# Four graph layers in one kernel: queries' rows stacked first, whole-row output products, finer waits

## The chip, the cores and the metric

The kernel runs on one core of a Trainium2 chip. The metric is the time of one execution in microseconds (us), measured on the device. Engines: PE (TensorE, matrix products), DVE (VectorE), ACT (ScalarE), POOL (GpSimd), SP (SyncE, which here only issues DMAs).

## What is computed

Eight graphs (B = 8) with 1024 nodes (N) and 256 features (D) pass through four attention layers. Cut to what matters:

```python
# layer 0: additive attention, leaky, masked
logits = q + swap(k); masked = leaky(logits + (1 - adj) * -1e9)
x = softmax(masked) @ proj + x
# layer 1: full attention with a mask, times Wc, layer norm
s = where(adj == 0, -1e18, (x Wq + bq)(x Wk + bk)^T / 16)
x = norm(x + (softmax(s) @ x) @ Wc)
# layer 2: 8 heads of 32, bias log(clip(adj))
x = norm(x + concat_h(softmax(q k^T / sqrt(32) + log adj) @ v) @ Wo + bo)
# layer 3: 8 heads of 32 on norm(x), weights times (0.25 + 0.75 adj), renormalized
h = x + concat_h(w @ v) @ Wo + bo
x = h + gelu(norm(h) @ Wf1 + bf1) @ Wf2 + bf2
```

## The kernel before

The nodes of a graph lie in T = 8 tiles of 128. The four layers of a graph are one loop body, `whole(b, final)`, written once for each engine; a loop runs it for graphs 0 to 6, and graph 7 follows as straight code. The order of instructions on each engine is written by hand, and counting semaphores tie the engines together. `lin_done` counts finished groups of PE's linear products, `act_emptied` and `dve_emptied` count groups that ACT or DVE have copied out of PSUM. The table `LINEAR` lists these groups in order, and `wait_emptied` turns a group's name into a count. PSUM has eight banks of 512 columns; `bank_of` and `bank_plan` say which group goes where, and a group waits until the previous user of its bank is emptied (`free_bank`).

**Layer 0.** For each tile t: DVE makes the masked row maximum (`masked_top`, L1344), ACT a slack term (`slack_of`, L1031), DVE the leaky value (`leaky`, L1360), ACT the exponential (`exp_of`, L1036). PE transposes the eight blocks of the probabilities (`attend`, L669), ACT copies them out (`copy_probs`, L975), PE multiplies them with the values (L680), and DVE takes the result into `y` (L1377). Tiles 0 and 1 of a graph, and the slack of tile 2, are made ahead, at the end of the graph before (`layer0_start`). PE begins a graph only when all four adds of the graph before (L1522, counted by `ff2_emptied`) are done.

**Layer 1.** PE transposes `y` (`turn`, L588), projects queries (`q1`, L617) and values (`v1`, L609), then makes scores (L860), transposes and values tile by tile. ACT and DVE empty the groups by turns (`empty_copy`, `empty`, L1397, L1400, L1403). PE waits for all of `y1_t` before `q1`, and for all of `v1` before the scores.

**Layers 2 and 3.** Queries and keys are split into a high and a low bf16 part (ACT L1102, DVE L1456, in the order of `PART_UNITS`: unit u is one half of q or k). SP copies these parts, six DMAs a head (L516), into stacks of 96 rows: `q_aug` (named region_q) and `k_aug` (region_k). POOL takes the difference of neighbouring key columns (`k_diff`, L1569), and from that PE makes the first tiles of maxima (L752), which DVE reduces (L1305, L1309). ACT copies ones next to the values (L1105). In layer 3, DVE makes masks from the exponentials of the adjacency (`make_mask3`, L1281; ACT L982), those of tiles 5, 6 and 7 between the units.

A head then goes tile by tile: scores on PE (L719, banks by `BANKS`), exponentials on ACT (L997, L1001), masks on DVE (L1295) or POOL (L1576), values on PE (L773, `values_at`), three tiles (`LAG`) behind the scores. ACT takes a head's sums and outputs to `o_raw` (`take_sums`, L1026), DMAs move them to `y_t` and `sums`, DVE inverts the sums (L1248), PE spreads them over rows (`spread`, L652), and DVE normalizes `y_t` (L1256). `spread(0)` covers the first four heads and stands in head 6, in front of tile 5's scores (`SPREAD_AT`).

**Output products** (`output_products`): for each pair of tiles, products with rows 0 to 127 (L631) and the 96 following ones (L633) of the output weights; the last head's 32 rows come apart, unnormalized with their sum (64 rows, L641). DVE adds them up (`add_products`, L1263, L1267, L1271), then statistics, POOL's rstd (L1586), and ACT's normalization (L1130), counted by `normal`. After layer 2's products PE also transposes the next graph's input (`x_t`, L588), makes its keys (L822) and projection (L831). Layer 3 ends with the turn of `h_t` (emptied by ACT L957 and DVE L1205), the feed-forward (L617 `ff1`, L609 `ff2`) and the last adds.

Of the kernel before, what the change touches and what calls it, by code (L numbers as in the profile page):

```python
# [25 lines left out]
P = 128  # L26
# [74 lines left out]
EARLY_EXPS = {2: {3: 0}, 3: {3: 1}, 4: {3: 2}, 5: {3: 3}, 6: {2: 4}}  # L101
# [11 lines left out]
    ("y1_t", range(4), "AD"), ("q1", range(4), "AD"), ("v1", range(4), "AD"),  # L113
# [9 lines left out]
    ("h_t", range(2), "AD"), ("ff1", range(6), "A"), ("h_t", range(2, 4), "AD"), ("ff1", range(6, 16), "A"),  # L123
# [19 lines left out]
def bank_of(name, i):  # L143
# [10 lines left out]
CONSTS = 12  # L154
# [6 lines left out]
DVE_STEPS = 133  # L161
DVE_STEPS_START = 10
# [9 lines left out]
def build(nc, a, out):  # L172
    B = out.shape[0]
    with ExitStack() as ctx:
# [53 lines left out]
        w_last = sb("w_last", [P, 2, D + 1])  # L228
# [203 lines left out]
        def _(sp):  # L432
# [37 lines left out]
            for i, name in enumerate(("L2_WoT", "L3_gnn_Wo")):  # L470
                for c in range(2):
                    load(w_last[2 * DK * c:2 * DK * c + DK, i, 0:D], a[name][D - DK:D, :])
# [12 lines left out]
            def graph(b, last):  # L485
# [13 lines left out]
                for layer in range(2):  # L499
# [59 lines left out]
        def _(pe):  # L559
# [20 lines left out]
            pe.wait_ge(setup_dve, 1 + 3 * C + C + 2)  # L580
            pe.wait_ge(const_made, CONSTS)
# [10 lines left out]
            def free_bank(name, i):  # L592
# [6 lines left out]
                pe.wait_ge(act_emptied, times(graph[0], N_ACT))  # L599
                pe.wait_ge(dve_emptied, times(graph[0], N_DVE))  # L600
# [21 lines left out]
            def output_products(b, layer, n):  # L622

                for i in range(4):
# [4 lines left out]
                    for j in range(2):  # L629
# [3 lines left out]
                        last = nc.tensor.matmul(ps[:, bank, j * D:(j + 1) * D], y_t[0:P - DK, 1, t * P:(t + 1) * P],  # L633
                                                w["o" + n][0:P - DK, 1, :], start=False, stop=True)
# [3 lines left out]
                    rows_in = slice(2 * DK * half, 2 * DK * (half + 1))  # L638
# [1050 lines left out]
```

## Time and profile before

| | |
|---|---|
| time, median of 3 runs | 4217.92 us (4214.86 to 4220.95) |
| the profiled execution | 4217.17 us |
| its span | 4215.4 us |
| mean granted clock | 0.983 of full speed |
| PE busy | 4005.1 us, 95% of the span |
| DVE, ACT, POOL busy | 69%, 52%, 43% |
| one graph (first transposes at 1614.48 and 2136.11 us) | 521.63 us |

A row of a timeline gives the start in us, the duration, the engine, the line and operation, the written and read tensors, and how many instructions were joined (x8). In brackets stands the idle time of the engine ahead of it and what ended that. All rows below are of this execution; those with times between 1613 and 2078 us belong to the fourth graph of eight, counted from 0 as graph 3, from 1614.48 us on (its predecessor's last add stands at 1613.34). "Half clock" is a granted clock of 0.50, which is 1.2 of 2.4 GHz.

### The profile page before, as it was taken

The numbers are of one execution on the slowest core, as the hardware profiler recorded it, in microseconds if no ns is written. First come the engines' busy times: TensorE is split into PE (matmuls) and PEld (weight loads), VectorE is DVE, ScalarE is ACT, GpSimd is POOL, SyncE is SP. The second block draws the span as 40 slices with busy tenths as digits, with TensorE's granted clock in tenths as the row PEclk, the third lists the DMA queues.
The fourth block names the chain that finished last, engine by engine and source line by source line (L and its number), as shares of the span: only waits on it lengthen the run. The fifth ranks groups of instructions, "written<-read, shape, count | busy, mean of one in ns | idle before, by whom it ended". The sixth has DMA issues, their size and how long they took to land. (4 is left out here: it accounts for less than half of the span.)

```text
span 4215.4 us, 70037 instructions
## 1 busy us (share of the span) xinstructions
PE 4005.1 (95%) x21296; PEld 2237.6 (53%) x21296; DVE 2899.4 (69%) x5254; ACT 2176.8 (52%) x3846; POOL 1825.9 (43%) x1019
## 2 busy tenths in 40 slices
PE   7999999999999999999999999999999999999999
PEld 6544475454754447544475444754457544574445
DVE  3787737877378774787647876488754887557883
ACT  3375533755336653366534665246653466435663
POOL 1174611746027560275503655036540466404562
PEclk9999999999999999999999999999999999999999
DMA  3201102011020110201102011020111201111010
GB/s 114 72 19 32 49 12 76 15 34 48 16 76 10 34 47 26 67 9 35 46 28 66 9 35 46 31 62 9 36 47 34 59 8 36 50 36 53 7 38 13
DMA packets 97521, 162.47 MB, mean 39 GB/s; under 512 B 24672, under 2 KB 48736, under 8 KB 97120
## 3 DMA queue, kind: packets, MB, share of 16 engines
q1 hardware_dynamic: 97120, 157.59, 12.8%
q8 instruction: 195, 3.19, 0.3%
q14 instruction: 206, 1.69, 0.1%
HBM read 83.25 MB, written 8.39 MB: 22 GB/s over the span
## 5 line engine op out<-in xcount | busy, mean ns | idle before, releaser
L1576 POOL TENSOR_TENSOR region_p<-region_p,mask 128x1024 f32<-128x1024 f32 x592 | 1390.2, 2361 | 371.9 <-ACT region_p L1001 371.8
L1309 DVE TENSOR_REDUCE row_max_bf<-ps 128x1 bf16<-128x1024 f32 x832 | 995.2, 1221 | 119.2 <-PE ps L752 116.7
L773 PE MATMUL ps<-region_p,shelf 128*64 128x512 f32 x4096 | 1053.0, 593 | 11.9 <-ACT o_raw L1026 11.9
L1001 ACT ACTIVATE region_p<-ps 128x512 f32<-128x512 f32 x1184 | 674.0, 597 | 327.2 <-PE ps L719 312.6
L719 PE MATMUL ps<-region_q,region_k 97*64 97x512 bf16 x4096 | 710.1, 389 | 11.8 <-DVE y_t L1256 6.7
L1295 DVE TENSOR_TENSOR region_p<-ps,mask 128x512 f32<-128x512 f32 x864 | 552.9, 681 | 97.9 <-ACT ps L997 97.8
L752 PE MATMUL ps<-region_k,region_q 96*64 96x512 bf16 x3712 | 597.8, 389 | 14.5 <-DVE row_max_bf L1305 14.5
L1586 POOL TENSOR_TENSOR rstd<-var_eps,minus_half 128x2 f32<-128x2 f32 (+1 forms) x160 | 116.5, 728 | 1024.0 <-DVE var_eps L1230 1024.0
L997 ACT ACTIVATE ps<-ps 128x512 f32<-128x512 f32 x864 | 466.0, 582 | 161.2 <-PE ps L719 156.4
L719 PEld LDWEIGHTS ps<-region_q,region_k 97*64 97x64 bf16 x4096 | 241.8, 110 | 408.4 <-DVE region_p L1295 116.6
L752 PEld LDWEIGHTS ps<-region_k,region_q 96*64 96x64 bf16 x3712 | 221.7, 112 | 428.7 <-issue 365.3
L773 PEld LDWEIGHTS ps<-region_p,shelf 128*64 128x64 f32 x4096 | 289.8, 136 | 191.4 <-issue 42.4
L1605 POOL TENSOR_SCALAR region_p<-mask 128x1024 f32<-128x1024 f32 x64 | 67.9, 1061 | 448.4 <-PE ps L669 429.2
L1084 ACT ACTIVATE region_p<-region_p,neg_top 128x1024 f32<-128x1024 f32 x64 | 73.5, 1149 | 350.9 <-DVE neg_top L1425 350.9
L617 PE MATMUL ps<-y_t,wf 128*128 128x512 f32 x512 | 228.2, 604 | 12.7 <-DVE y_t L1205 11.5
L680 PE MATMUL ps<-values,region_k 128*128 128x256 f32 x1024 | 236.1, 386 | 0.0
L860 PE MATMUL ps<-y_t,region_q 128*128 128x512 f32 x512 | 229.7, 594 | 6.4 <-DVE shelf L1403 6.4
L680 PE MATMUL ps<-shelf,region_k 128*128 128x256 f32 x1024 | 231.6, 379 | 0.0
L1305 DVE CUSTOM_DVE_ANT_0 lead<-lead,ps 128x512 bf16<-128x512 bf16 x192 | 124.9, 685 | 139.6 <-ACT lead L1012 130.2
L680 PEld LDWEIGHTS ps<-values,region_k 128*128 128x128 f32 x1024 | 195.1, 195 | 25.2
L975 ACT COPY region_k<-ps 128x512 f32<-128x512 f32 (+1 forms) x128 | 100.1, 782 | 198.4 <-PE ps L669 198.4
L680 PEld LDWEIGHTS ps<-shelf,region_k 128*128 128x128 f32 x1024 | 189.6, 190 | 23.1
(173 smaller groups left out, 5187.2 us busy)
## 6 DMA issues: line engine op xcount, KB each, us to landing
mask<-in_adj SPq DMA_DIRECT2D x64, 512.0 KB, 7.2
mask<-in_adj_t SPq DMA_DIRECT2D x64, 512.0 KB, 3.5
y_t<-o_raw SPq DMA_DIRECT2D x224, 64.0 KB
region_q<-region_p SPq DMA_DIRECT2D x192, 64.0 KB, 2.0
region_k<-region_p SPq DMA_DIRECT2D x192, 64.0 KB, 2.0
region_q<-mask_exp SPq DMA_DIRECT2D x192, 64.0 KB, 2.0
region_k<-mask_exp SPq DMA_DIRECT2D x192, 64.0 KB, 2.0
x_in<-in_x SPq DMA_DIRECT2D x9, 1024.0 KB, 6.0
```

Source lines behind the costliest of these rows:

```text
L617: last = nc.tensor.matmul(ps[:, bank, :], weight[:, c, m * P:(m + 1) * P], y_t[:, c, half * HALF:(half + 1) * HALF], start=(c == 0), stop= ...
L680: last = nc.tensor.matmul(ps[:, 6 + (t - 1) % 2, 0:D], probs_t[:, (t - 1) % 2, k, :], (values0, values)[layer][:, k, :], start=(k == 0), s ...
L719: last = nc.tensor.matmul(ps[64 * m:64 * m + 64, BANKS["scores", h, t, c], :], k_aug[0:AUG, h, t * P + 64 * m:t * P + 64 * m + 64], q_aug[ ...
L752: last = nc.tensor.matmul(ps[64 * m:64 * m + 64, pair_of(n, t) + c, :], q_aug[0:AUG - 1, n, t * P + 64 * m:t * P + 64 * m + 64], keys, sta ...
L773: last = nc.tensor.matmul(ps[64 * c:64 * c + 64, VALUE_BANK, :], values_and_one, probs[:, t % RING, c * HALF:(c + 1) * HALF], start=(t == ...
L860: last = nc.tensor.matmul(ps[:, 2 * (t % 2) + n, :], q_t[:, c, t * P:(t + 1) * P], y_t[:, c, n * HALF:(n + 1) * HALF], start=(c == 0), sto ...
L997: nc.scalar.activation(scores_t, scores_t, ACT.Exp, scale=DK ** -0.5).then_inc(exp_done, 1)
L1001: nc.scalar.activation(probs[:, t % RING, c * HALF:(c + 1) * HALF], scores_t, ACT.Exp, scale=DK ** -0.5).then_inc(exp_done, 1)
L1295: nc.vector.tensor_tensor(probs[:, t % RING, cut], ps[:, BANKS["scores", h, t, c], :], mask[:, t, cut], ALU.mult).then_inc(masked_dve, 1)
L1305: nc.vector.tensor_tensor_reduce(lead[:, t % 2, :], lead[:, t % 2, :], ps[:, pair_of(h[1], t) + 1, :], 1.0, LOWEST, ALU.add, ALU.max, row_ ...
L1309: nc.vector.tensor_reduce(row_max_bf[i][:, t:t + 1], flat[:, pair_of(h[1], t) * HALF:(pair_of(h[1], t) + 2) * HALF], AX.X, ALU.max)\
L1576: nc.gpsimd.tensor_tensor(p, p, mask[:, t, :], ALU.mult).then_inc(masked_pool, 1)
```

## The change

1. SP waits for the query part, issues the three query DMAs of the first head, then waits for the key part (before: waited for the key part, then issued all six).
2. Output products read whole 128 rows: `w_last` gets a plane for each half with zero rows, and the last 32 rows of the second half of the output weights are set to zero in the setup.
3. Layer one: the turns of tiles 0 to 3 come ahead of the last values, `y1_t` and `q1` are interleaved, and the scores wait for half of `v1` first.
4. `spread(0)` comes behind the scores of head 6, tile 5; head 6 takes the sums of head 5 one half tile earlier; head 7 holds back the values that came behind its fourth tile's scores until behind the fifth's; some exponentials of the adjacency move to earlier heads (`EARLY_EXPS`).
5. At a graph's start, tile 2 is made ahead as well (`leaky(2)`, `exp_of(2)`), ACT copies a tile's probabilities ahead of the next exponential, and PE's first transposes wait for two of the four last adds, the second ones for all.
6. In layer 3, `make_mask3(5)` comes before the units, 6 and 7 behind units 1 and 3.
7. ACT's ones copy covers half as much and is cut in two, behind maxima 1 and 3.
8. `h_t` 0 and 1 are both emptied by ACT; `x_t` and `key0` get other banks.

The core of the diff:

```diff
+            order += [("scores", h, t, 0), ("scores", h, t, 1)]
             if (h, t) == SPREAD_AT:
                 order += [("spread", 0, 0), ("spread", 0, 1)]
-            order += [("scores", h, t, 0), ("scores", h, t, 1)]
...
-EARLY_EXPS = {2: {3: 0}, 3: {3: 1}, 4: {3: 2}, 5: {3: 3}, 6: {2: 4}}
+EARLY_EXPS = {2: {3: 0}, 3: {1: 1, 5: 2}, 4: {3: 3}, 5: {3: 4}}
...
+    if name == "x_t":
+        return 2 + i % 2
+    if name == "key0":
+        return i
...
-                        wait_emptied(sp, b, "k" + "23"[layer] + "." + str(g), 1)
                         for j in range(4):
-                            for aug, stack in ((q_aug, (q_high, q_low, q_high)), (k_aug, (k_high, k_high, k_low))):
+                            for side, aug, stack in (("q", q_aug, (q_high, q_low, q_high)),
+                                                     ("k", k_aug, (k_high, k_high, k_low))):
+                                if j == 0:
+                                    wait_emptied(sp, b, side + "23"[layer] + "." + str(g), 1)
...
-                        last = nc.tensor.matmul(ps[:, bank, j * D:(j + 1) * D], y_t[0:P - DK, 1, t * P:(t + 1) * P],
-                                                w["o" + n][0:P - DK, 1, :], start=False, stop=True)
+                        last = nc.tensor.matmul(ps[:, bank, j * D:(j + 1) * D], y_tile(1, t), w["o" + n][:, 1, :],
+                                                start=False, stop=True)
...
-                        nc.tensor.matmul(ps[:, bank, 0:D + 1], o_raw[1][rows_in, t % 4 * P:(t % 4 + 1) * P],
-                                         w_last[rows_in, layer, :], start=True, stop=True).then_inc(lin_done, 1)
+                        nc.tensor.matmul(ps[:, bank, 0:D + 1], o_raw[1][:, t % 4 * P:(t % 4 + 1) * P],
+                                         w_last[:, half, layer, :], start=True, stop=True).then_inc(lin_done, 1)
...
-                    if (h, t) == SPREAD_AT:
-                        spread(b, layer, 0)
...
-                    between = h < H - 2 and t - 1 in DVE_TILES[h] and (t >= LAG or h > 0)
+                    between = (h < H - 2 or h == H - 2 and t == 2) and t - 1 in DVE_TILES[h] and (t >= LAG or h > 0)
...
-                    if not between:
-                        values_at(b, layer, h, t)
+                    if (h, t) == SPREAD_AT:
+                        spread(b, layer, 0)
+                    if between or (h, t) == (H - 1, LAG):
+                        continue
+                    if (h, t) == (H - 1, LAG + 1):
+                        with_values(b, layer, h, 0)
+                    values_at(b, layer, h, t)
...
-                pe.wait_ge(ff2_emptied, b * 4)
+                pe.wait_ge(ff2_emptied, b * 4 - 2)
...
-                for i in range(2):
-                    wait_emptied(pe, b, "h_t", i)
+                wait_emptied(pe, b, "h_t", 1)
...
-                    if t == LAG and h in (H - 2, H - 1):
+                    if t == LAG and h == H - 1:
                         take_sums(b, layer, h - 1)
                     for c in range(2):
-                        if (t, c) == (LAG - 1, 1) and 0 < h < H - 2:
+                        if (t, c) == (LAG - 1, 1) and 0 < h < H - 1:
                             take_sums(b, layer, h - 1)
...
                 slack_of(b, 2)
+                exp_of(b, 2)
...
-                for t in range(T):
+                copy_probs(b, 0, 0)
+                for t in range(1, T):
                     copy_probs(b, 0, t)
+                    if 3 <= t + 1 < T:
+                        exp_of(b, t + 1)
                     if t + 2 < T:
-                        exp_of(b, t + 2)
-                    if t + 3 < T:
-                        slack_of(b, t + 3)
+                        slack_of(b, t + 2)
...
-                    nc.scalar.copy(head_values[:, :, DK:2 * DK], ones[:, 0:DK].rearrange("p (n k) -> p n k", n=1)
-                                   .broadcast_to([P, T * H, DK]))
...
+                        if t in (1, 3):
+                            lower = slice(T * H // 4 * (t // 2), T * H // 4 * (t // 2 + 1))
+                            nc.scalar.copy(head_values[:, lower, DK:2 * DK], ones[:, 0:DK]
+                                           .rearrange("p (n k) -> p n k", n=1).broadcast_to([P, T * H // 4, DK]))
...
                                 empty_turn(b, "h_t", 0)
+                                empty(b, "h_t", 1, y_t[:, 1, 0:HALF], bias=cols["b2"][:, 1:2], scale=cols["g2"][:, 1:2])
...
                         empty_turn("y3_t", 0)
+                        make_mask3(b, 5)
...
-                        elif 1 <= u < 4:
-                            make_mask3(b, 4 + u)
+                        elif u in (1, 3):
+                            make_mask3(b, 6 + u // 2)
...
-                        if layer and i == 3:
-                            empty_turn("h_t", 0)
```

How instructions stand now, at three places. First SP, in front of layer two: its first two heads' copies from the high and low parts (region_p) into the stacks of queries (region_q) and keys (region_k). Before:

```order
L516 DMA region_q<-region_p 32x1024 [waits dve_emptied]
L516 DMA region_q<-region_p 32x1024 x2
L516 DMA region_k<-region_p 32x1024 x3
L516 DMA region_q<-region_p 32x1024 x3
L516 DMA region_k<-region_p 32x1024 x3
```

and with the change:

```order
L523 DMA region_q<-region_p 32x1024 [waits dve_emptied]
L523 DMA region_q<-region_p 32x1024 x2
L422 REGISTER_ALU
L523 DMA region_k<-region_p 32x1024 [waits dve_emptied]
L523 DMA region_k<-region_p 32x1024 x2
L523 DMA region_q<-region_p 32x1024 x3
L523 DMA region_k<-region_p 32x1024 x3
```

The wait for DVE's key part stands behind the first three query DMAs; the first wait is now for the query part.

Second, PE from layer zero's last tile to layer one's projections (L588 and L596 are the turns of y, L617 and L626 the queries, L680 and L690 layer zero's values). Before:

```order
L669 MATMUL ps<-ident,region_p 128x128 x8
L680 MATMUL ps<-values,region_k 128x256 x16
L588 MATMUL ps<-ident,y 128x128 x16
L423 REGISTER_ALU
L424 REGISTER_ALU
L415 REGISTER_ALU
L617 MATMUL ps<-y_t,w_q 128x512 x2
L417 REGISTER_ALU
L617 MATMUL ps<-y_t,w_q 128x512 x6
```

and with the change:

```order
L677 MATMUL ps<-ident,region_p 128x128 x8
L690 MATMUL ps<-values,region_k 128x256 x8
L596 MATMUL ps<-ident,y 128x128 x8
L690 MATMUL ps<-values,region_k 128x256 x8
L420 REGISTER_ALU
L626 MATMUL ps<-y_t,w_q 128x512 x2
L596 MATMUL ps<-ident,y 128x128 x8
L626 MATMUL ps<-y_t,w_q 128x512 x2
L420 REGISTER_ALU
L422 REGISTER_ALU
L626 MATMUL ps<-y_t,w_q 128x512 x4
```

Half of the turns moved in front of the last tile's eight value products, and the first queries in front of the other half.

Third, DVE at the start of layer three, as the last graph's straight code shows it (L1456 and L1491 are units, L1281 and L1309 masks, L1205 and L1233 emptied turns). Before:

```order
L1205 TENSOR_SCALAR y_t<-ps,c_g,c_b 128x512
L1456 SCALAR_TENSOR_TENSOR region_p<-ps,c_bq,region_p 128x512
L1205 TENSOR_SCALAR y_t<-ps,c_g,c_b 128x512
L1456 SCALAR_TENSOR_TENSOR region_p<-ps,c_bk,region_p 128x512
L1281 SCALAR_TENSOR_TENSOR mask<-mask,mask_exp 128x1024
L1456 SCALAR_TENSOR_TENSOR region_p<-ps,c_bq,region_p 128x512
L1281 SCALAR_TENSOR_TENSOR mask<-mask,mask_exp 128x1024
L1456 SCALAR_TENSOR_TENSOR region_p<-ps,c_bk,region_p 128x512
L1281 SCALAR_TENSOR_TENSOR mask<-mask,mask_exp 128x1024
```

and with the change:

```order
L1233 TENSOR_SCALAR y_t<-ps,c_g,c_b 128x512
L1309 SCALAR_TENSOR_TENSOR mask<-mask,mask_exp 128x1024
L1491 SCALAR_TENSOR_TENSOR region_p<-ps,c_bq,region_p 128x512
L1233 TENSOR_SCALAR y_t<-ps,c_g,c_b 128x512
L1491 SCALAR_TENSOR_TENSOR region_p<-ps,c_bk,region_p 128x512
L1309 SCALAR_TENSOR_TENSOR mask<-mask,mask_exp 128x1024
L1491 SCALAR_TENSOR_TENSOR region_p<-ps,c_bq,region_p 128x512
L1491 SCALAR_TENSOR_TENSOR region_p<-ps,c_bk,region_p 128x512
L1309 SCALAR_TENSOR_TENSOR mask<-mask,mask_exp 128x1024
```

The mask of tile 5 stands two units earlier, and no mask stands between the third and the fourth unit any more.

## Rows read from the trace of the kernel before

**Rows 1.** The page's busy times: engine, us, share of the span, instructions.

```profile
PE 4005.1 (95%) x21296; PEld 2237.6 (53%) x21296; DVE 2899.4 (69%) x5254; ACT 2176.8 (52%) x3846; POOL 1825.9 (43%) x1019
```

**Rows 2.** PE's waits: line, what was waited for, us in all, times, longest.

```profile
PE ps L588 <- DVE y L1263: 12.0, 8, 1.6
PE ps L773 <- ACT o_raw L1026: 11.9, 24, 0.7
...
PE ps L652 <- DVE sums L1248: 7.0, 24, 0.5
PE ps L719 <- DVE y_t L1256: 6.7, 32, 0.2
```

**Rows 3.** Windows: us; busy us (instructions) of PE, PEld, DVE, ACT, POOL; granted clock.

```profile
1616.30:1619.70 3.40, 2.97 (x11) 2.77 (x12) 2.96 (x5) 1.53 (x3) 1.31 (x2) 0.50 0.01 5
1930.30:1933.70 3.40, 3.40 (x13) 1.87 (x9) 1.40 (x4) 1.19 (x2) 0.98 (x1) 0.50 0.43 103
1947.40:1954.20 6.80, 6.80 (x34) 2.63 (x32) 6.01 (x8) 3.98 (x8) 4.92 (x3) 0.50 0.41 100
```

**Rows 4.** Timeline of PE, layer two, late heads.

```profile
1869.41 0.60 PE L719 MATMUL ps<-region_q,region_k 97*64 97x512 bf16 x4
1869.84 1.02 PE L773 MATMUL ps<-region_p,shelf 128*64 128x512 f32 x4
```

**Rows 5.** Timeline at the start of a graph, DVE and PE.

```profile
1613.34 0.69 DVE L1522 TENSOR_TENSOR y<-ps,y 128x512 f32<-128x512 f32 x1 [6.21 <-PE ps L609]
1614.48 1.06 PE L669 MATMUL ps<-ident,region_p 128*128 128x128 f32 x8 [1.18 <-DVE y L1522]
...
1622.54 1.04 PE L669 MATMUL ps<-ident,region_p 128*128 128x128 f32 x8
...
1627.23 1.06 PE L669 MATMUL ps<-ident,region_p 128*128 128x128 f32 x8 [0.20 <-ACT region_k L975]
```

**Rows 6.** Timeline of PE in layer one.

```profile
1655.94 7.13 PE L617 MATMUL ps<-y_t,w_q 128*128 128x512 f32 x16 [0.86 <-DVE y_t L1397]
...
1670.76 7.13 PE L860 MATMUL ps<-y_t,region_q 128*128 128x512 f32 x16 [0.78 <-DVE shelf L1403]
```

**Rows 7.** Timeline in front of layer two's k_diff.

```profile
1744.30 0.75 DVE L1456 SCALAR_TENSOR_TENSOR region_p<-ps,c_bq,region_p 128x512 bf16<-128x512 f32 x1 [2.96 <-ACT region_p L1102]
...
1746.80 1.80 SPq L516 DMA_DIRECT2D region_q<-region_p  x3
...
1753.58 0.41 PE L752 MATMUL ps<-k_diff,region_q 96*64 96x512 bf16 x2 [1.54 <-POOL k_diff L1569]
```

**Rows 8.** Timeline in front of layer three's k_diff.

```profile
1917.73 1.22 DVE L1281 SCALAR_TENSOR_TENSOR mask<-mask,mask_exp 128x1024 f32<-128x1024 f32 x1
...
1918.98 1.15 ACT L982 ACTIVATE mask_exp<-mask,minus_ones 128x1024 f32<-128x1024 f32 x1 [2.04 <-DVE mask L1281]
...
1923.04 3.60 PE L617 MATMUL ps<-y_t,w_k 128*128 128x512 f32 x8
...
1923.40 2.04 SPq L516 DMA_DIRECT2D region_q<-region_p  x3
...
1930.13 0.49 PE L752 MATMUL ps<-k_diff,region_q 96*64 96x512 bf16 x2 [3.49 <-POOL k_diff L1569]
```

**Rows 9.** Timeline of layer two's products and the turn of y3.

```profile
1883.56 0.70 PE L631 MATMUL ps<-w_o,y_t 128*128 128x256 f32 x2
...
1886.55 0.70 PE L631 MATMUL ps<-w_o,y_t 128*128 128x256 f32 x2
...
1907.83 1.11 ACT L1130 ACTIVATE shelf<-y,shift,rstd 128x256 f32<-128x256 f32 x2
...
1909.07 1.09 PE L588 MATMUL ps<-ident,shelf 128*128 128x128 f32 x8
```

**Rows 10.** Timeline at the start of layer three's feed-forward.

```profile
2076.07 0.81 DVE L1205 TENSOR_SCALAR y_t<-ps,c_g,c_b 128x512 f32<-128x512 f32 x1
...
2077.01 3.67 PE L617 MATMUL ps<-y_t,wf 128*128 128x512 f32 x4 [1.65 <-DVE y_t L1205]
```

More of the change, by code:

```diff
@@ L112 @@
 LINEAR = [
-    ("y1_t", range(4), "AD"), ("q1", range(4), "AD"), ("v1", range(4), "AD"),
+    ("y1_t", range(2), "AD"), ("q1", range(1), "AD"), ("y1_t", range(2, 4), "AD"), ("q1", range(2, 3), "AD"),
+    ("q1", range(1, 4, 2), "AD"), ("v1", range(4), "AD"),
     ("y2_t", range(2), "AD"), ("q2.0", range(1), "D"), ("k2.0", range(1), "D"),
@@ L122 @@
     *(unit for i in range(4) for unit in (("o3", range(i, i + 1), "D"), ("z3", range(2 * i, 2 * i + 2), "D"))),
-    ("h_t", range(2), "AD"), ("ff1", range(6), "A"), ("h_t", range(2, 4), "AD"), ("ff1", range(6, 16), "A"),
+    ("h_t", range(2), "A"), ("ff1", range(6), "A"), ("h_t", range(2, 4), "AD"), ("ff1", range(6, 16), "A"),
 ]
@@ L160 @@
 NORMS = T + len(NORM_ORDER)
-DVE_STEPS = 133
-DVE_STEPS_START = 10
+DVE_STEPS = 125
+DVE_STEPS_START = 7
 def emptied_before(name, i):
@@ L598, in free_bank @@
                         return bank
-                pe.wait_ge(act_emptied, times(graph[0], N_ACT))
-                pe.wait_ge(dve_emptied, times(graph[0], N_DVE))
+                if name != "q1":
+                    pe.wait_ge(act_emptied, times(graph[0], N_ACT))
+                    pe.wait_ge(dve_emptied, times(graph[0], N_DVE))
                 return bank
@@ L675, in attend @@
                         pe.wait_ge(t_dve, b * T + t)
+                    elif t == 1:
+                        pe.wait_ge(ff2_emptied, b * 4)
                     if layer or t > 2:
@@ L1074, in whole @@
                 for half in range(2):
-                    empty_copy(b, "y1_t", 2 * half, y_t[:, 0, half * HALF:(half + 1) * HALF])
-                for i in range(0, 4, 2):
+                    i = 2 * half
+                    empty_copy(b, "y1_t", i, y_t[:, 0, half * HALF:(half + 1) * HALF])
                     empty(b, "q1", i, q_t[:, i // 2, 0:HALF], bias=cols["bq1"][:, i // 2:i // 2 + 1])
@@ L1322, in _ @@
                 row_in = slice(2 * DK * c + DK, 2 * DK * c + DK + 1)
-                last = nc.vector.memset(w_last[row_in, :, D:D + 1], 1.0)
+                last = nc.vector.memset(w_last[row_in, c, :, D:D + 1], 1.0)
             last.then_inc(const_made, 1)
@@ L1331, in _ @@
             dve.wait_ge(setup_mm, 1)
+            dve.sem_inc(passed, 1)
+            for key in ("o2", "o3"):
+                nc.vector.memset(w[key][P - DK:P, 1, 0:D], 0.0).then_inc(last_zero, 1)
             for c in range(C):
@@ L1347, in masked_top @@
                 dve.sem_inc(passed, 1)
-                then(nc.vector.tensor_tensor_reduce(s, s, key_row[:, :], 1.0, LOWEST, ALU.add, ALU.max,
-                                                    top[:, t:t + 1]))
+                nc.vector.tensor_tensor_reduce(s, s, key_row[:, :], 1.0, LOWEST, ALU.add, ALU.max,
+                                               top[:, t:t + 1]).then_inc(s_ready, 1)
+                dve.wait_ge(s_ready, times(b, 2 * T) + t + 1)
                 then(nc.vector.tensor_scalar(top2[:, t:t + 1], top[:, t:t + 1], q_n[:, t:t + 1], None, ALU.add))
@@ L1369, in layer0 @@
                         masked_top(b, t + 3)
+                    if t == T:
+                        nc.vector.tensor_copy(y_t[:, 1, 0:HALF], unit("y1_t", 1)).then_inc(dve_emptied, 1)
                     if t > 0:
@@ L1388, in start @@
                 masked_top(b, 2)
+                leaky(b, 2)
             def whole(b, final):
@@ L1394, in whole @@
                 layer0(b)
-                for half in range(2):
-                    nc.vector.tensor_copy(y_t[:, 1, half * HALF:(half + 1) * HALF], unit("y1_t", 2 * half + 1))\
-                      .then_inc(dve_emptied, 1)
+                nc.vector.tensor_copy(y_t[:, 1, HALF:N], unit("y1_t", 3)).then_inc(dve_emptied, 1)
                 for i in (1, 3):
```

43 lines of the change are left out of this document (28 added, 15 removed).

## The prediction

> **What bounds the kernel now.** I read the busy shares first: TensorE (PE) is busy for 95% of the span, VectorE and the others for 69% or less [rows 1]. So an edit pays only where it takes time out of PE's own sequence, and the first thing to look for is where PE stands still. PE's list of waits [rows 2] answers that: no wait is long, but the same short ones return in each of the eight graphs: those of the heads for o_raw, sums and y_t come 24, 24 and 32 times, the one at the next graph's turn 8 times. Then I read the granted clock in short windows [rows 3]: in some stretches of 3.4 or 6.8 us it is 0.50, PE's lower level of 1.2 GHz, with PE busy nearly all the time. Two of them follow a wait of PE: one behind the start of the graph, one behind layer three's k_diff. Last I went through one graph (the fourth, from 1614.48 us) on the timeline, place by place as the diff touches it.
>
> One reading aid for all that follows. A matmul's record ends after the next one has started: four scores are recorded with 0.60 us, but the group behind them starts 0.43 us after them [rows 4]. A wait therefore costs PE its idle time and about 0.17 us more.
>
> **The change part by part,** for one graph, then times its count.
>
> *Start of a graph.* PE's first transposes (T0) start 0.45 us after the last add of the graph before has ended (1613.34 + 0.69 = 1614.03), behind 1.18 us of idle [rows 5]. T0 does not read that add's result; the change lets it wait only for the adds two before. I leave the 0.45 us as the price of any start: 0.73 us saved, 7 times, 5 us. From the third tile on, T2 to T3 takes 4.69 us [rows 5], of which 0.20 + 0.17 us is a wait for ScalarE's copy. With the third tile made ahead, ScalarE's exponential for a later tile no longer stands in front of that copy: 0.37 x 3 tiles x 8 graphs = 9 us. The window at half clock [rows 3] lasts 3.40 us, with 2.97 us of PE work that would take half of it: 1.5 us. The same view shows it in six of the eight graphs; I let it go with the wait ahead of it: 9 us. Against this, the setup must make a third tile before it folds the weights: one VectorE operation over 1024 columns, such as that of 1.22 us in [rows 8], and the wait for its input, 2 us once. Sum 21 us; bounds 3 us (only T0) and 25 us.
>
> *Layer one.* The query projection waits 0.86 us for the last emptied y_t, the scores wait 0.78 us for the last values [rows 6]. Now other matmuls stand between each producer and its reader. (0.86 + 0.78 + 2 x 0.17) is 1.98 us a graph; over eight, with the first graph's wait absent from the list, 15 us. Bounds 8 and 16 us.
>
> *Queries first, layer two.* SyncE (SP) starts the three query copies at 1746.80 us, when the key part is ready too; the query part was ready at 1744.30 + 0.75 = 1745.05 us [rows 7]. Sent then, they are out of the way before the keys are ready, and the key copies go 1.80 us earlier. PE's wait for k_diff, 1.54 + 0.17 us, would be gone. But the next tiles of maxima need VectorE, which is still finishing masks, so part of it comes back there. I take 1.1 us between 0.6 and 1.7: 9 us.
>
> *Queries first and masks, layer three.* PE is out of work at 1923.04 + 3.60 = 1926.64 us and waits 3.49 us for k_diff [rows 8]. The chain before it runs through ScalarE's exponential (1918.98, 1.15 us), which waits for VectorE's mask of tile 5 (1.22 us, 1917.73), and only then through the projections' parts. With that mask made ahead of the units, both leave the chain: up to 2.37 us. The query copies, 2.04 us, no longer stand in front of the keys' [rows 8]. Together 4.41 us against a wait of 3.49 us, so I take all of 3.49 + 0.17 = 3.66 us. The cover is thin (0.75 us): if VectorE or ScalarE is later than this by more, the rest returns as a wait. Behind this wait stands the second half-clock window, 3.40 us of it all busy [rows 3]: half, 1.7 us, is its price, and I count 1.6 us of it as gone, in all eight graphs. 5.3 x 8 = 42 us. Bounds 0 and 44 us.
>
> The rows show that the clock falls where a pause of 3.66 us came first, and where one of 1.18 us came first [rows 5, 8]. The Trainium skill, "TensorE: Matmul & The Clock Gate", section "A second HAM failure mode: psum-queue depth-cycling", says that short idles between groups of matmuls are enough to make the clock oscillate; by it the windows would stay, since shorter waits are left all around them, and the sum would be about 22 us smaller. No run here separates the two yet; the window in the heads, with PE busy for 6.80 of 6.80 us [rows 3], shows that a busy PE does not exclude half clock either. That is the first rival below.
>
> *Heads six and seven.* Spreading moves behind the sixth tile's scores, the sums are taken earlier, and head seven holds back the values of its fourth tile. PE's waits there are those for o_raw, sums and y_t: 11.9 + 7.0 + 6.7 = 25.6 us in all [rows 2]. The change gives each of them scores to run first. I take 25.6 us and leave out the 0.17 us per wait, because some will come back shorter. Bounds 10 us (only the o_raw waits) and 39 us (all, with the 0.17 us for each of 80).
>
> *Whole-row products.* One group of eight products and four of 64 rows goes from 1883.56 to 1886.55, 2.99 us [rows 9]. Twelve matmuls of 256 columns at the steady 0.43 us for two would take 2.58 us; the extra 0.4 us stands where 64 rows follow 96 and 128 follow 64. With 128 rows everywhere I take it as gone: 0.4 x 4 groups, 1.6 us for a layer. In layer two, PE also loses the wait at the next graph's turn, 12.0 us for eight [rows 2], by other banks. But the program goes on to the turn of y3 at 1909.07 us, which waits for ScalarE's normalized rows (1907.83 + 1.11 = 1908.94 us) [rows 9], and these hang on VectorE, which runs without a gap from the products on. So PE mostly waits there instead. The products' rows come on average 0.8 us earlier and the last 1.6: I take 1.2 us, between 0 and 3.3 (1.6 + 1.5 + 0.17, all of it): 10 us.
>
> *Layer three's end.* The feed-forward waits 1.65 us for VectorE's second half of h_t, which starts at 2076.07 and takes 0.81 us [rows 10], behind other work of VectorE. Now ScalarE empties both halves, one behind the other, with nothing between. For that I put the second half, as long as now, 0.4 us earlier, and for the products ahead of it another 1.0 of their 1.6 us: 1.4 us. Bounds 0.3 (the swap alone) and 1.82 (the whole wait): 11 us.
>
> ScalarE's ones copy, halved and cut in two, now stands among its work on the first maxima. I cost it at nothing: less is copied than before, and PE has values to project meanwhile. Without that cover it could hand PE a wait no longer than the range of layer two's term allows for.
>
> **Sum.** 21 + 15 + 9 + 42 + 26 + 10 + 11 = 134 us. From the profiled execution's 4217.17 us this leaves 4083; the median of the runs lies 0.75 us above that execution: 4084 us. Taking only the lower bounds (28 us) would leave some 4190, only the upper ones (179 us) 4039.
>
> **The rivals.**
> - *The windows at half clock stay* where they are now. For it: one of those in the heads has no idle in it at all [rows 3]. Against: both of these two begin right behind a wait that shrinks. Price 9 + 1.6 x 8 = 22 us: 4106 us. Chance 0.17.
> - *k_diff stays late.* VectorE makes mask, parts and emptied turns in one queue, and the mask moved ahead can delay the parts of the first units by its 1.22 us. Then the 42 us and the 9 us of the k_diff waits don't come: 4135 us. For it: the margin of 0.75 us. Chance 0.15.
> - *More comes than I count*: the tails in the heads, the 3.4 us behind the products. Some 4045 us. Chance 0.04.
> - *Nothing measurable.* The waits are all short, and each could be met again a few matmuls later: 4209 to 4226 us. Against: at least the k_diff wait has no later point in the same chain that needs it. Chance 0.03.
> - *Slower, by the clock in the heads.* Maxima and heads run for 130 us a layer (1753.58 to 1883.56 us [rows 7, 9]) with PE almost always busy, and one window at half clock lies there already [rows 3]. If denser work drew the clock down there for longer, each microsecond of work at half clock would cost one more. To eat 134 us it must be 17 us of work per graph, a stretch of 34 us at 0.50, five times that of now; beyond 35 us the kernel is slower, say 4235 us. Chance 0.03.
>
> **How the numbers follow.** The forecast, all parts about as costed (4050 to 4100), has 0.58. A measurement of this kernel can tell about 0.2%, 8.4 us, from no change. All cases but the last two are faster by more: 0.58 + 0.17 + 0.15 + 0.04 = 0.94; same 0.03, slower 0.03. The range runs from 4045, near the upper bounds, to 4140, which takes in late k_diff with something to spare; it leaves out the last two cases and the ends of the others.
>
> **What would show it.** Right: PE's list of waits without k_diff in layer three, and with less than 10 us for o_raw, sums and y_t together; groups of products 2.6 us apart; the feed-forward's wait under 0.5 us; a new wait of about 1 us at y3's turn; no half clock behind the graph's start and layer three's k_diff. Wrong: k_diff still in the list with over 20 us, which would put the VectorE queue in place of SP's order; or half clock in longer stretches of the heads.

## The result and the profile after

The changed kernel takes 4082.62 us (median of 4 runs, 4079.21 to 4085.32), the kernel before, timed with it, 4216.39 us (4 runs): a ratio of 0.967, 95% interval 0.966 to 0.969. The forecast was 4084. The profiled execution took 4080.63 us, with a span of 4078.8 and a mean granted clock of 0.991.

PE's busy time fell from 4005.1 to 3932.7 us [rows 1], its share rose by a point:

```profile
PE 3932.7 (96%) x21296; PEld 2231.4 (55%) x21296; DVE 2911.2 (71%) x5249; ACT 2167.0 (53%) x3870; POOL 1837.8 (45%) x1019
```

PE's list of waits after the change (line, what was waited for, us in all, times, longest) has no k_diff, no o_raw and no y_t of the heads any more; of [rows 2], the sums are left (7.7 us), and of the 12.0 us at the next graph's turn, 5.3 us now stand one step later, at its keys (`DVE y L1291`, 7 times). New are the waits for ScalarE's normalized rows and for its copies of h_t; the one for VectorE's masks in the heads (`region_p`) has grown from 4.4 us, 12 times, to 11.8:

```profile
PE ps L765 <- DVE row_max_bf L1333: 29.5, 37, 1.3
PE ps L677 <- ACT region_k L998: 13.7, 15, 1.2
...
PE ps L596 <- ACT shelf L1157: 12.0, 15, 1.3
PE ps L727 <- DVE region_p L1323: 11.8, 23, 0.9
PE ps L626 <- ACT y_t L980: 9.3, 8, 1.2
...
PE ps L660 <- DVE sums L1276: 7.7, 8, 1.1
```

Windows of the fourth graph, behind the start and behind layer three's k_diff (columns as in [rows 3]): the same places are at full clock now.

```profile
1568.75:1572.15 3.40, 2.97 (x18) 2.77 (x19) 0.00 (x0) 1.30 (x2) 1.53 (x2) 1.00 0.20 67
1871.92:1875.32 3.40, 3.40 (x23) 2.09 (x24) 2.03 (x5) 2.05 (x4) 1.15 (x1) 1.00 0.46 113
```

To see where the 136.5 us between the two profiled executions come from, I took from both timelines the start of the first matmul of each stage in each graph. The table has the mean length of a stage in us, and what it saves over eight graphs (the first row: over seven starts), beside the term of the sum that it answers to. "Third k_diff group" is the third group of PE's first maxima, behind two groups of values.

| stage, from first matmul to first matmul | before | after | saved | term |
|---|---|---|---|---|
| last feed-forward half to the next T0 (FF2 to T0) | 28.91 | 27.91 | 7.0 | 5 |
| T0 to T2 | 8.15 | 6.99 | 9.2 | 9, the clock |
| T2 to T7 | 22.70 | 22.52 | 1.4 | 9, the pace |
| setup, up to the first T0 | 53.90 | 58.95 | -5.0 | -2 |
| T7 to layer one's scores | 25.38 | 23.31 | 16.6 | 15 |
| layer two: projections to third k_diff group | 24.71 | 23.76 | 7.7 | 9 |
| layer three: the same | 25.85 | 20.72 | 41.1 | 42 |
| heads six and seven, layer two | 30.55 | 29.23 | 10.5 | 26, both layers |
| heads six and seven, layer three | 29.61 | 27.97 | 13.1 | |
| layer two's products to layer three's projections | 28.23 | 26.45 | 14.2 | 10 |
| layer three's products to feed-forward | 14.64 | 13.17 | 11.8 | 11 |
| first half of the feed-forward (the clock) | 29.08 | 28.44 | 5.1 | none |

The rest, 3.8 us, is spread over the other stages; the last rival's longer stretches of half clock in the heads did not come: from the third k_diff group to head six, the eight graphs together are 1.3 us (layer two) and 1.8 us (layer three) shorter. So the sum came out right, but not each of its terms. The table says where the time went, not which edit did it: the orders of layer one, of the sums and spreading in heads six and seven, and of h_t were not undone by themselves below.

The rows of layer three that answer to [rows 8]: SP starts the queries 1.9 us ahead of the keys, k_diff ends at 1870.33 + 1.15 = 1871.48 us, and PE goes on without a wait when its projections are done (1868.39 + 3.60, less the overlap).

```profile
1865.03 1.80 SPq L523 DMA_DIRECT2D region_q<-region_p  x3
...
1866.95 1.77 SPq L523 DMA_DIRECT2D region_k<-region_p  x3
...
1868.39 3.60 PE L626 MATMUL ps<-y_t,w_k 128*128 128x512 f32 x8
...
1870.33 1.15 POOL L1602 TENSOR_TENSOR k_diff<-region_k 96x512 bf16<-96x512 bf16 x1 [14.52 <-DMA region_k<-region_p]
...
1871.92 0.41 PE L765 MATMUL ps<-k_diff,region_q 96*64 96x512 bf16 x2
```

### The profile page after: what moved, and what is told of

The parts are those of the page before. It is cut to its first block and busy times, and to the rows that moved or that the text cites. A ratio compares the mean times of both kernels' runs of the same rounds, so it can differ in the third digit from the quotient of the medians.

```text
span 4078.8 us, 69814 instructions
## 1 busy us (share of the span) xinstructions
PE 3932.7 (96%) x21296; PEld 2231.4 (55%) x21296; DVE 2911.2 (71%) x5249; ACT 2167.0 (53%) x3870; POOL 1837.8 (45%) x1019
## 5 line engine op out<-in xcount | busy, mean ns | idle before, releaser
L727 PE MATMUL ps<-region_q,region_k 97*64 97x512 bf16 x4096 | 701.5, 387 | 11.8 <-DVE region_p L1323 11.8
L1020 ACT ACTIVATE ps<-ps 128x512 f32<-128x512 f32 x864 | 465.3, 583 | 142.6 <-PE ps L727 136.5
L1638 POOL TENSOR_SCALAR region_p<-mask 128x1024 f32<-128x1024 f32 x64 | 79.3, 1239 | 421.3 <-PE ps L677 403.0
L690 PE MATMUL ps<-values,region_k 128*128 128x256 f32 x1024 | 234.0, 382 | 3.1 <-DVE y L1412 3.1
L626 PE MATMUL ps<-y_t,wf 128*128 128x512 f32 x512 | 223.2, 594 | 9.3 <-ACT y_t L980 9.3
L690 PE MATMUL ps<-shelf,region_k 128*128 128x256 f32 x1024 | 231.6, 379 | 0.0
L690 PEld LDWEIGHTS ps<-values,region_k 128*128 128x128 f32 x1024 | 190.6, 191 | 28.9 <-issue 4.6
L690 PEld LDWEIGHTS ps<-shelf,region_k 128*128 128x128 f32 x1024 | 189.6, 190 | 23.1
```

The lines of the kernel that those rows point to most:

```text
L626: last = nc.tensor.matmul(ps[:, bank, :], weight[:, c, m * P:(m + 1) * P], y_t[:, c, half * HALF:(half + 1) * HALF], start=(c == 0), stop= ...
L690: last = nc.tensor.matmul(ps[:, 6 + (t - 1) % 2, 0:D], probs_t[:, (t - 1) % 2, k, :], (values0, values)[layer][:, k, :], start=(k == 0), s ...
L727: last = nc.tensor.matmul(ps[64 * m:64 * m + 64, BANKS["scores", h, t, c], :], k_aug[0:AUG, h, t * P + 64 * m:t * P + 64 * m + 64], q_aug[ ...
L1020: nc.scalar.activation(scores_t, scores_t, ACT.Exp, scale=DK ** -0.5).then_inc(exp_done, 1)
```

## Experiments

All are timed in the same way as the change; the times are medians.

### Layer three's k_diff: the queue or the masks

Two versions undo one edit each, the third undoes both.

```diff
 x1_keys
+                        wait_emptied(sp, b, "k" + "23"[layer] + "." + str(g), 1)
                         for j in range(4):
...
-                                if j == 0:
-                                    wait_emptied(sp, b, side + "23"[layer] + "." + str(g), 1)
 x2_masks
-                        make_mask3(b, 5)
...
-                        elif u in (1, 3):
-                            make_mask3(b, 6 + u // 2)
+                        elif 1 <= u < 4:
+                            make_mask3(b, 4 + u)
```

x3_both takes both edits.

> The changed kernel (4082.6 us) with the wait for the key part back in front of all six stacking DMAs. Theory (both edits are needed in layer three, with the 0.75 us of margin worked out before): PE waits there for k_diff again, 2.04 - 0.75 = 1.3 us a graph, and 1.54 us in layer two, of which 0.6 us was lost there anyway: some 4102 us, up to 4115 with half clock back. Rival (the order of the masks alone does it in layer three): no wait for k_diff in layer three, only layer two's 8 us back, 4091 us.

> The changed kernel with the masks of tiles 5, 6 and 7 back behind units 1, 2 and 3 of layer three. Theory: 2.37 - 0.75 = 1.6 us of waiting for k_diff in layer three come back in each graph, 4097 us, up to 4110 with half clock. Rival (queries first alone does it): nothing moves, 4083 us.

> The changed kernel with both undone, keys' wait first and the old order of the masks. Theory (the wait and the half clock behind it are one effect): 3.5 + 1.6 us in layer three and 1 us in layer two come back in each graph, 4131 us, and the window at half clock stands behind k_diff again in all graphs. Rival (the clock went up for another reason): the wait comes back without the window, 4119 us.

Measured: 4102.53, 4094.87 and 4139.89 us. The first matmul behind k_diff in layer three, one timeline each, x1_keys, x2_masks and x3_both:

```profile
1886.96 0.41 PE L764 MATMUL ps<-k_diff,region_q 96*64 96x512 bf16 x2 [1.49 <-POOL k_diff L1601]
```

```profile
1876.35 0.41 PE L765 MATMUL ps<-k_diff,region_q 96*64 96x512 bf16 x2 [1.46 <-POOL k_diff L1601]
```

```profile
1903.75 0.64 PE L764 MATMUL ps<-k_diff,region_q 96*64 96x512 bf16 x2 [3.50 <-POOL k_diff L1600]
```

Both edits are needed to end the wait. Masks alone (x1) take 3.50 - 1.49 = 2.01 us off it, queries first alone (x2) 3.50 - 1.46 = 2.04, where I had 2.37 and 2.04; together 4.05 us against 3.50 + 0.17, so the margin is 0.38 us and not 0.75. The change's timeline agrees: PE starts 0.44 us after k_diff's end, in x1 to x3, where it waits, 0.05 us after it. For the clock, either edit was nearly enough: behind 3.50 us of pause it is 0.50, behind 1.49 us it is 1.00. The windows behind k_diff, x3_both and x1_keys:

```profile
1903.75:1910.00 6.25, 6.25 (x20) 3.43 (x22) 1.40 (x4) 1.78 (x4) 1.15 (x1) 0.50 0.42 102
```

```profile
1886.96:1890.36 3.40, 3.40 (x22) 2.09 (x24) 1.41 (x5) 1.47 (x3) 0.69 (x1) 1.00 0.41 101
```

The stage behind k_diff is 1.64 us or more longer in all eight graphs of x3_both, as it was before; in none of x1_keys, and in one of x2_masks, the last, where the pause is not 1.46 but 2.02 us:

```profile
3891.21 0.41 PE L765 MATMUL ps<-k_diff,region_q 96*64 96x512 bf16 x2 [2.02 <-POOL k_diff L1601]
```

In five graphs of x3_both it is some 3 us longer, as half clock lasts longer there than before (6.25 us in the window shown); that is part of why it took 4139.89 us where I expected 4131. The Trainium skill, "TensorE: Matmul & The Clock Gate", section "A second HAM failure mode: psum-queue depth-cycling", says that PE's short idles between groups of matmuls, when frequent enough, made the clock of a measured kernel oscillate. Here that did not decide: pauses of 1.46 to 1.62 us left the clock at 1.00 behind layer three's k_diff in all fifteen graphs that had them. They do not always: behind layer two's k_diff, the 1.54 us of x1_keys were followed by half clock in one graph of eight.

### Products and banks

```diff
 x4_products
-                        last = nc.tensor.matmul(ps[:, bank, j * D:(j + 1) * D], y_tile(1, t), w["o" + n][:, 1, :],
-                                                start=False, stop=True)
+                        last = nc.tensor.matmul(ps[:, bank, j * D:(j + 1) * D], y_t[0:P - DK, 1, t * P:(t + 1) * P],
+                                                w["o" + n][0:P - DK, 1, :], start=False, stop=True)
...
+                    rows_in = slice(2 * DK * half, 2 * DK * (half + 1))
...
-                        nc.tensor.matmul(ps[:, bank, 0:D + 1], o_raw[1][:, t % 4 * P:(t % 4 + 1) * P],
-                                         w_last[:, half, layer, :], start=True, stop=True).then_inc(lin_done, 1)
+                        nc.tensor.matmul(ps[:, bank, 0:D + 1], o_raw[1][rows_in, t % 4 * P:(t % 4 + 1) * P],
+                                         w_last[rows_in, half, layer, :], start=True, stop=True).then_inc(lin_done, 1)
 x10_banks
-    if name == "x_t":
-        return 2 + i % 2
-    if name == "key0":
-        return i
```

> The changed kernel with output products of 96 and 64 rows again. Theory: groups 2.99 us apart again, 1.5 us a layer of PE time, but in layer two the wait at y3's turn (1.25 us now) takes most of it up: 0.5 us there and 1.0 us in layer three a graph, 4095 us. Rival (PE's time counts in full): 3 us a graph, 4107 us. Second rival (the chain of VectorE and ScalarE sets both ends): 4083 us.

> The changed kernel with the old banks of x_t and key0. Theory (behind layer two's products the gain came from the banks, because ScalarE gets to its copies of x_t and its norms earlier): PE's wait at the turn of x_t is back and y3's turn comes 1.5 us later in each graph, 4095 us. Rival (the chain through VectorE sets y3's turn): the wait only moves from y3's turn to that of x_t, 4083 us.

Measured: 4093.03 and 4092.28 us. Without whole rows, the products of each layer two take 1.48 us longer again, and y3's turn waits 1.3 us less: 2.1 us are lost in eight graphs. In layer three 8.5 us are lost. With the old banks, PE stands longer at the turn of x_t than it did before the change, because its products are done sooner (x10_banks):

```profile
1847.94 1.53 PE L592 MATMUL ps<-ident,x_in 128*128 128x128 f32 x12 [2.56 <-DVE y L1287]
```

Of these, 1.3 us come back at y3's turn; 1.0 us is lost in most graphs, and a few lose 1 to 3 us more to half clock. So what I had put down to the products in layer two, 1.2 us, is mostly the banks: ScalarE has its copies of x_t in its queue ahead of the norms, and with the earlier turn both come earlier. Taken out alone, the rows cost 0.3 and the banks 1.0 us; together they are worth 1.8. They overlap: on the old banks, the rows still gain 0.7 us in the graphs without half clock (28.17 us in the kernel before, 27.49 in x10_banks). The new wait at y3's turn (1.27 us) is where it was forecast:

```profile
1833.23 0.59 PE L640 MATMUL ps<-w_o,y_t 128*128 128x256 f32 x2
...
1835.82 0.59 PE L640 MATMUL ps<-w_o,y_t 128*128 128x256 f32 x2
...
1854.36 1.09 PE L596 MATMUL ps<-ident,shelf 128*128 128x128 f32 x8 [1.27 <-ACT shelf L1157]
```

The groups stand 2.59 us apart (1835.82 - 1833.23), against 2.99 in [rows 9].

### The start of a graph

```diff
 x5_before_t0 (on the kernel before)
-                pe.wait_ge(ff2_emptied, b * 4)
+                pe.wait_ge(ff2_emptied, b * 4 - 2)
...
+                    if not layer and t == 1:
+                        pe.wait_ge(ff2_emptied, b * 4)
 x6_after_t0 (on the changed kernel)
-                pe.wait_ge(ff2_emptied, b * 4 - 2)
+                pe.wait_ge(ff2_emptied, b * 4)
```

> The kernel before with one edit alone: the first transposes of a graph wait for two of the four last adds, the first values for all. Theory (the pause ahead of a graph makes the clock fall): 0.87 us less at each of 7 starts, and the window at half clock behind T0 is gone, 1.45 us in six graphs: 15 us less than before. Rival (the clock falls there for another reason, and it was the third tile made ahead that raised it): the windows stay and only 6 us are gained.

> The changed kernel with the old wait of the first transposes for all four adds. Theory: 7 x 0.87 us come back, and the windows at half clock with them, 9 us: 4098 us. Rival (the third tile made ahead keeps the clock up): 4089 us and no such windows.

Measured: x5_before_t0 4227.98 us (10 runs) against 4220.24 of the kernel before (13 runs), ratio 1.002 (1.001 to 1.003): 0.2% longer, not 15 us shorter. x6_after_t0 4086.22 us, 3.6 more than the change. My theory fell twice. In x5, PE starts 1.05 us sooner on average and then waits for a tile that is not ready; the window at half clock is not gone, but stands some 8 us later, over the values of the second tile. Timeline and window of x5_before_t0, fifth graph:

```profile
2144.71 1.06 PE L669 MATMUL ps<-ident,region_p 128*128 128x128 f32 x8
2146.97 1.07 PE L669 MATMUL ps<-ident,region_p 128*128 128x128 f32 x8 [1.19 <-ACT region_k L977]
...
2153.98 1.06 PE L669 MATMUL ps<-ident,region_p 128*128 128x128 f32 x8 [2.49 <-ACT region_k L977]
2154.88 5.31 PE L682 MATMUL ps<-values,region_k 128*128 128x256 f32 x16
```

```profile
2155.30:2158.70 3.40, 3.40 (x9) 2.70 (x8) 2.64 (x8) 2.28 (x4) 0.99 (x1) 0.50 0.00 0
```

From the last feed-forward half to T7 of the next graph, the four versions take, in us, the mean of seven starts:

| | old wait of T0 | earlier T0 |
|---|---|---|
| two tiles made ahead | 59.81 (before) | 60.13 (x5) |
| third tile made ahead | 58.10 (x6) | 57.17 (the change) |

The two edits belong together: the earlier T0 costs 0.32 us without the third tile and saves 0.93 with it; the third tile saves 1.71 us alone and 2.96 behind the earlier T0. The starts are 2.2 us of x5's loss. In its profiled execution, 17.1 us longer than that of the kernel before, much of the rest is half clock at other places, which the edit does not touch: behind the feed-forward's start in six graphs instead of three (5.1 us), and ahead of layer two's k_diff in two (3.4 us). In x6, six graphs start behind the same pause of 1.18 us as before, and the window at half clock comes back in two of them, and in the last graph behind 0.78 us. So the pause does not decide alone whether the clock falls there, and what does is not settled.

### The pace of layer zero

```diff
 x7_light (on the changed kernel)
+                    cols_in = slice(0, N) if t < 3 else slice(0, P)
-                    nc.gpsimd.tensor_scalar(scores[:, t % 3, :], mask[:, t, :], -1.0, 1e9, ALU.add, ALU.mult)
+                    nc.gpsimd.tensor_scalar(scores[:, t % 3, cols_in], mask[:, t, cols_in], -1.0, 1e9, ALU.add, ALU.mult)
```

> The changed kernel with GpSimd making the penalties of layer zero's tiles 3 to 7 for 128 of 1024 columns only; this leaves out seven eighths of that masking. Theory (GpSimd and VectorE hold each other up when they run at the same time, so VectorE's maximum takes 2.06 instead of 1.22 us and its chain sets 4.49 us a tile): the maximum takes 1.2 us and a tile 4.31 us, 1 us a graph less, 4075 us. Rival (PE itself needs 4.49 us a tile): nothing moves, 4083 us.

Measured: 4079.78 us, 2.8 less than the change, too little to choose between the two expectations; but T2 to T7 takes 21.88 us instead of 22.52, 5.2 us in eight graphs. VectorE's maximum takes at most 1.31 us, where the change has up to 2.06 and the kernel before 1.23. So GpSimd's penalties do hold up VectorE, but this explains about 0.6 of the 1.0 us a graph that I had expected of it. The changed kernel at that place (GpSimd, PE and VectorE):

```profile
1579.47 1.27 DVE L1393 SCALAR_TENSOR_TENSOR region_p<-region_p,q_n,mask_exp 128x1024 f32<-128x1024 f32 x1
1579.50 2.15 POOL L1638 TENSOR_SCALAR region_p<-mask 128x1024 f32<-128x1024 f32 x1 [3.69 <-PE ps L677]
1579.70 3.69 PE L690 MATMUL ps<-values,region_k 128*128 128x256 f32 x16 [0.39 <-DVE y L1412]
1580.66 2.06 DVE L1381 CUSTOM_DVE_ANT_0 region_p<-region_p,key_row 128x1024 f32<-128x1024 f32 x1
```

GpSimd's penalty takes 1.04 us alone; here it starts 0.03 us behind VectorE's leaky value and lasts until 0.9 us after it, and VectorE's maximum lasts 0.8 us longer than alone. I read this as each waiting for the other's instruction to end, and PE waits for VectorE behind them.

### Heads six and seven, layer two

```diff
 x8_nohold
-                    if between or (h, t) == (H - 1, LAG):
-                        continue
-                    if (h, t) == (H - 1, LAG + 1):
-                        with_values(b, layer, h, 0)
-                    values_at(b, layer, h, t)
+                    if not between:
+                        values_at(b, layer, h, t)
 x11_mask
-EARLY_MASKS = {2: 0, 4: 1}
+EARLY_MASKS = {2: 0, 7: 1}
```

> The changed kernel without head seven's hold: the values behind its fourth tile's scores run at once again. Theory (in layer two PE waits for the inverted sums instead, so the hold gave nothing there, and 0.44 us in layer three): 4086 us, with a wait for o_raw of 0.4 us twice a graph and layer two's wait for the sums shorter by as much. Rival (the hold is what freed both layers): 0.6 us twice a graph, 4092 us.

> The changed kernel with layer three's mask of tile 1 made behind head seven's eighth tile instead of its fifth. Theory (VectorE is without a gap from there to y3's turn): PE's wait for layer two's sums, 0.94 us, goes, and y3's turn waits as much longer: 4083 us. Rival (the wait for the sums is PE's own loss): 8 us less, 4075 us.

Measured: 4087.26 and 4081.09 us. Without the hold, PE's list of waits has o_raw again, and the sums have less (x8_nohold):

```profile
PE ps L783 <- ACT o_raw L1046: 6.1, 16, 0.4
...
PE ps L660 <- DVE sums L1273: 4.7, 8, 0.7
```

Layer three loses 0.43 us a graph, layer two nothing: there the hold only moved its 0.4 us into the wait for the inverted sums. That wait comes from a mask of layer three that VectorE makes in between. The changed kernel (VectorE and PE), layer two, head seven:

```profile
1822.55 1.89 DVE L1309 SCALAR_TENSOR_TENSOR mask<-mask,mask_exp 128x1024 f32<-128x1024 f32 x1
...
1825.56 0.93 DVE L1276 RECIPROCAL sums<-sums 128x128 f32<-128x128 f32 x1
...
1826.71 1.16 PE L660 MATMUL ps<-sums,sel 16*128 16x128 f32 x16 [0.94 <-DVE sums L1276]
```

With this mask made later (x11_mask) the wait is gone and the stage 1.0 us shorter, but 0.8 us comes back as a wait, not at y3's turn as I had expected, but earlier, at the turn of x_t for ScalarE's copies:

```profile
1840.57 1.14 PE L596 MATMUL ps<-ident,x_in 128*128 128x128 f32 x8 [1.02 <-ACT region_q L976]
```

### VectorE's order in the setup and in layer two

```diff
 x9_better (on the changed kernel)
-BOUNDED_AFTER = {2: (0,), 3: (1,), 4: (2,), 5: (3,), 6: (4, 5), 7: (6, 7)}
+BOUNDED_AFTER = {2: (0,), 3: (1,), 4: (2,), 5: (3,), 6: (4, 5)}
+BOUNDED_LATE = {3: 6, 5: 7}
...
                         maximum(b, layer, FIRST, 0, t)
+                        if layer == 0 and t in BOUNDED_LATE:
+                            m = BOUNDED_LATE[t]
+                            dve.wait_ge(mask_loaded[m], b * 32 + 32)
+                            nc.vector.tensor_scalar(mask[:, m, :], mask[:, m, :], 1e-8, None, ALU.max)\
+                              .then_inc(g_ready, 1)
...
-                leaky(b, 2)
+                if not isinstance(before, int):
+                    leaky(b, 2)
...
+            leaky(1, 2)
             dve.wait_ge(fold_mm, 1)
```

> The changed kernel with two moves in VectorE's order: in the setup the third tile's leaky value comes behind the weights' first fold, under the wait for PE's products, and in layer two the bounds of the last two masks come behind the maxima of tiles 3 and 5. Theory: 1.9 us once in the setup, and 1.29 us a graph of PE's wait for the first maxima, in the seven graphs that have it, 4072 us. Rival (the wait only moves to a later tile's maximum): 4081 us.

Measured: 4073.15 us (5 runs, 4069.79 to 4080.58), ratio to the kernel before 0.966 (0.964 to 0.967). The change has 0.967 (0.966 to 0.969), so by the times alone the gain over it is likely and not shown; the traces show it at both places. Layer two's stage up to the third k_diff group is 1.29 us shorter in five graphs and 0.25 to 0.33 in the other three, 7.4 us in all. No later maximum waits more: PE's wait for maxima falls from 29.5 us, 37 times, to

```profile
PE ps L766 <- DVE row_max_bf L1334: 24.0, 32, 1.3
```

while its wait for masks in the heads rises from 11.8 to 14.4 us. In the setup, the first T0 stands between 58.9 and 61.7 us in the versions with the change's setup, so its place says little. But from VectorE's first operation on `q_n` to T0 it takes 58.95 - 43.70 = 15.25 us in the change (15.24 to 15.42 in all versions with its setup) and 58.91 - 45.36 = 13.55 us here, as in the kernel before (53.90 - 40.31 = 13.59). The change and x9_better:

```profile
43.70 0.17 DVE L1418 TENSOR_SCALAR slack_q<-q_n 128x8 f32<-128x8 f32 x1 [19.85 <-ACTq L1197]
...
58.95 1.94 PE L677 MATMUL ps<-ident,region_p 128*128 128x128 f32 x8 [1.92 <-DVE row_const L1570]
```

```profile
45.36 0.17 DVE L1419 TENSOR_SCALAR slack_q<-q_n 128x8 f32<-128x8 f32 x1 [21.08 <-ACTq L1198]
...
58.91 1.94 PE L678 MATMUL ps<-ident,region_p 128*128 128x128 f32 x8 [2.08 <-DVE row_const L1578]
```

So the third tile costs 1.7 us in the setup, and this order takes them back.

## Why the prediction was right in sum, and where its terms were not

*The places were right.* Layer one (16.6 for 15 us), layer two's k_diff (7.7 for 9), layer three's k_diff with its clock (41.1 for 42), the heads (23.6 for 26) and layer three's end (11.8 for 11) came about as costed. The undoing of single edits shows the mechanism for layer three's k_diff, with the margin at 0.38 instead of 0.75 us: "up to 2.37 us" of the masks were 2.01. In layer two, 13.4 us came up to the first k_diff, and 5.7 of them went again to waits for VectorE's maxima, as the prediction had it.

*The pace of layer zero was the step that failed*: "0.37 x 3 tiles x 8 graphs = 9 us" gave 1.4. The wait for ScalarE's copy did go. But tile after tile it was VectorE's chain that came next, and the new order puts its maximum beside GpSimd's penalties. That I had not asked: what will run at the same time now? A part of the loss, 0.6 us a graph, is shown by x7_light; the rest is open.

*The setup* costs 5 us and not 2. What I had counted, the third tile, was about right: 1.7 us (x9_better). The other 3.4 us stand ahead of it: VectorE's first operation on `q_n` starts at 43.70 us instead of 40.31. The two x_t banks instead of four, for which PE waits in the setup too (1.58 us), are not the cause: with the old banks (x10_banks) it starts at 44.39 us. In the timeline there are VectorE's new memsets (0.55 us) and half clock in PE's products for the keys (5.18 us for 3.70); what the rest is stays open.

*The clock.* The windows I had let go, behind the start and behind k_diff, are gone, for 9.2 and 13.1 us of the saving. A third one, behind the feed-forward's start in three of the eight graphs, went too, 5.1 us that I had not counted; PE's pause ahead of it is 1.18 us in place of 1.65. My reason, the pause ahead, holds for k_diff (x1 to x3) and fell for the start (x5, x6).

*Behind layer two's products* the size was about right (14.2 for 10), but the sentence "I take 1.2 us" rested on the products' rows, and the runs put more to the banks (1.0 us when undone) than to the rows (0.3 us). "So PE mostly waits there instead" was right: 1.27 us at y3's turn.

*In the heads*, all of layer two's gain is head six's (12.6 us of it, less 2.1 by half clock in one graph of head seven). The waits of head seven came back as one for the sums, since VectorE makes a mask in front of them, and head six has a new one for VectorE's masks, 0.41 us in each of the two layers, where it was 0.29 us in one. In the list of what would show it, "the feed-forward's wait under 0.5 us" was wrong: it is 1.18 us, ScalarE emptying two halves one behind the other. The term was right all the same: of its 1.48 us a graph, 1.06 are the products' rows, which bring the turn forward (x4_products), and 0.4 the shorter wait.

That two terms came out too large (pace, setup: 11 us) and two too small (banks, the feed-forward's clock: 9 us) is luck, and it is why the sum is so close; it was no better known than the sum of the errors, some 10 us either way.

## What to carry to other kernels

When two things hold up the same point, cost each edit against the whole wait: here either alone took 2.0 of 3.5 us, the second edit the rest, and the clock came back nearly as well with one as with both. An edit that lets an engine start sooner is worth nothing until what it needs next is sooner too (x5: 0.32 us more from graph to graph). And where a wait goes, look for the engine that is next in line, and for what will then run beside it.

## What the runs showed of the hardware

VectorE and GpSimd held each other up: 1.04 us became 2.15 and 1.22 became 2.06 where they met. The Trainium skill, "SBUF — State Buffer", section "SBUF: two separate sides", says that the port pair which both share is locked by one of them for the length of an instruction; the trace agrees within 0.15 us: the delays are 1.11 and 0.84 us, and the other engine's instruction had 1.24 and 0.99 us to go.

The granted clock fell to 0.50 behind PE's pauses of 3.49 to 3.63 us ahead of layer three's k_diff in all eight graphs of x3_both, and behind the one of 2.02 us in x2_masks; behind 1.46 to 1.62 us it stayed at 1.00, fifteen times. But the same pause was not always followed by the same clock: behind 1.18 us at a graph's start it fell in six of six graphs before and in two of six with x6_after_t0, behind 1.65 us ahead of the feed-forward in three of seven before and six of seven in x5_before_t0. Over the whole execution the mean rose from 0.983 to 0.991, which is at most some 35 us of the 136 (0.017 x 4215 less 0.009 x 4079).
